# Dense attention: the first quad's weighing moved into the next step, the output path one quarter to one step later

### What is the reference?

```python
att = jnp.einsum('bhqd,bhkd->bhqk', qp, kp) * (1.0 / jnp.sqrt(jnp.float32(hd)))
att = jnp.where(m, att, jnp.float32(-1000000000.0))   # causal, and a mask
att = jax.nn.softmax(att, axis=-1)
y = jnp.einsum('bhqk,bhkd->bhqd', att, vp)
y = y.transpose(0, 2, 1, 3).reshape(Bn, Tq, Cn)
return y @ Wo + bo
...
x = _layernorm(x + _L0_xattn_ref(ctx_1024, x, ctx_1024, mask_BxSxS2_bf1, ...), axis=-1)
...
x = _layernorm(x + _L1_attn_ref(x, L1_attn_Wq, L1_attn_bq, ...), axis=-1)
```

### Which lines change?

In the stages over all keys the weighing of a batch's first quad moves from quarter 3 to quarter 0 of the next step, ahead of the second quad's, and the transposes of the raw output follow it there instead of standing at the end of quarter 3 of the step before. The rest of the output goes a quarter later: division and transpose of the output in quarter 1, its copy on ScalarE behind the exponentials of quarter 1, projection in quarter 2, statistics in quarter 3, the normalised output in quarter 1 of the step after. The diff, all in `attention`:

```diff
+    LATE = 1 if in_parts else 0
...
# GpSimd
-                        if q == 2 and b.within(NB):
+                        if q == 2 + LATE and b.within(NB):
 
                             wait(pool, stats_ready, b, 1, 1)
                             pool.tensor_tensor(var_eps[:], mv[:, 1:2], c.eps[:], ALU.add).then_inc(var_ready, 1)
...
# TensorE
                         b, j = (t, q - 3) if q >= 3 else (prev, q + 1)
-                        if b.within(NB):
+                        if in_parts and q == 0 and b.within(NB):
+                            weigh_v(b, 0)
+                        if b.within(NB) and not (in_parts and q == 3):
                             weigh_v(b, j)
-                        if q == 0 and prev2.within(NB) and not scrambled:
+                        if in_parts and q == 0 and prev2.within(NB):
+                            transpose_o(prev2)
+                        if q == LATE and prev2.within(NB) and not scrambled:
                             transpose_on(prev2)
-                        if q == 1 and prev2.within(NB) and not scrambled:
+                        if q == 1 + LATE and prev2.within(NB) and not scrambled:
                             project_out(prev2)
...
-                        if q == 3 and prev.within(NB):
+                        if q == 3 and prev.within(NB) and not in_parts:
                             transpose_o(prev)
...
# ScalarE, behind the exponentials of the quarter
-                        if q == (2 if scrambled else 0) and prev2.within(NB):
+                        if q == (2 if scrambled else LATE) and prev2.within(NB):
                             wait(act, ont_done, prev2, 1, 1)
...
# VectorE
-                    if q == 2 and b.within(NB):
+                    if q == 2 + LATE and b.within(NB):
                         wait(dve, y_done, b, 1, 1)
...
-                        if q == 0 and t.plus(-3).within(NB):
+                        if q == 1 and t.plus(-3).within(NB):
                             apply(t.plus(-3))
...
-                        if q == 0 and prev2.within(NB):
+                        if q == LATE and prev2.within(NB):
                             normalise(prev2)
```

### What does the profiler show before the change?

The page is one execution under the profiler, slowest core; times in us unless marked ns, Lnnn a source line. Parts: engine busy times, 40 slices in busy tenths (PEclk is TensorE's granted clock), DMA queues, the critical chain, the costliest instruction groups (busy, mean ns, idle before and its releaser), DMA issues. The chain is left out here.

```text
span 2921.6 us, 75130 instructions
## 1 busy us (share of the span) xinstructions
PE 2178.6 (75%) x24633; PEld 1413.8 (48%) x24633; DVE 2456.8 (84%) x10974; ACT 1735.8 (59%) x5608; POOL 2031.5 (70%) x2516
## 2 busy tenths in 40 slices
PE   5766676676666999699987997677776667744998
PEld 2333333333324666577764665345554444423776
DVE  7999999999994998667765887699999999895676
ACT  3444444444434888355545886688888888852444
POOL 5767767776764777455555776599889999864555
PEclk8778777778777999699997999788889998875999
DMA  2000000000002333100004332011111111101000
GB/s 68 7 9 8 9 7 9 8 9 7 9 6 77 116 116 108 34 4 8 8 12 120 109 108 77 16 20 21 21 21 22 21 21 21 20 10 37 4 12 15
DMA packets 223372, 97.68 MB, mean 33 GB/s; under 512 B 89618, under 2 KB 210084, under 8 KB 222884
## 3 DMA queue, kind: packets, MB, share of 16 engines
q1 hardware_dynamic: 222884, 92.06, 11.4%
HBM read 60.51 MB, written 31.47 MB: 31 GB/s over the span
## 5 line engine op out<-in xcount | busy, mean ns | idle before, releaser
L509 POOL TENSOR_SCALAR L_attn_keep<-L_attn_s,L_attn_top 128x128 f32<-128x128 f32 x512 | 299.8, 603 | 227.3 <-DVE L_attn_top L926 227.3
L2131 POOL TENSOR_TENSOR L_ffn_hid_lo<-L_ffn_hid,L_ffn_hid_hi 128x512 fp32r<-128x512 f32 x216 | 278.8, 1291 | 239.9 <-ACT L_ffn_hid_hi L2208 239.7
L1346 POOL TENSOR_SCALAR L_xattn_keep<-L_xattn_s,L_xattn_cut 128x128 f32<-128x128 f32 x512 | 345.6, 691 | 78.6 <-DVEq L1665 78.3
L926 DVE MAX8 L_attn_top<-L_attn_work 128x8 f32<-128x128 f32 x1536 | 340.7, 302 | 0.0
L665 PE MATMUL bank<-ident,L_attn_p 128*128 128x128 f32 x1024 | 180.6, 305 | 207.1 <-POOL L_attn_p L513 207.1
L665 PEld LDWEIGHTS bank<-ident,L_attn_p 128*128 128x128 f32 x1024 | 134.3, 155 | 352.5 <-POOL L_attn_p L513 341.8
L935 DVE MATCH_REPLACE8 L_attn_work<-L_attn_top,L_attn_work 128x128 f32<-128x128 f32 x1024 | 276.6, 300 | 0.0
L2268 DVE TENSOR_TENSOR L_ffn_prod<-L_ffn_silu,bank 128x512 f32<-128x512 f32 x216 | 148.3, 687 | 147.0 <-PE bank L2146 134.4
L2218 ACT ACTIVATE L_ffn_silu<-bank 128x512 f32<-128x512 f32 x216 | 129.1, 598 | 233.1 <-PE bank L2146 231.1
L819 ACT ACTIVATE L_attn_s<-bank 128x512 f32<-128x512 f32 x128 | 76.4, 597 | 268.7 <-PE bank L650 268.7
L1435 PE MATMUL bank<-L_xattn_k_bd,L_xattn_q 128*128 128x512 f32 x256 | 154.0, 686 | 63.1 <-POOL L_xattn_k_bd L1363 33.9
(11 more groups left out here) (325 smaller groups left out, 7550.0 us busy)
## 6 DMA issues: line engine op xcount, KB each, us to landing
L_xattn_parts<-L_xattn_split SPq DMA_DIRECT2D x32, 256.0 KB, 2.2
L_attn_parts<-L_attn_split SPq DMA_DIRECT2D x32, 256.0 KB, 2.0
L_xattn_k_st<-L_xattn_parts SPq DMA_DIRECT2D x96, 64.0 KB, 1.9
L_xattn_q_st<-L_xattn_parts SPq DMA_DIRECT2D x96, 64.0 KB, 2.0
L_attn_k_st<-L_attn_parts SPq DMA_DIRECT2D x96, 64.0 KB, 1.9
L_attn_q_st<-L_attn_parts SPq DMA_DIRECT2D x96, 64.0 KB, 2.0
x_after<-L_attn_x_new SPq DMA_DIRECT2D x64, 64.0 KB, 1.5
L_xattn_x_tok<-x_after SPq DMA_DIRECT2D x64, 64.0 KB, 1.9
```

The lines of the kernel that those rows point to most:

```text
L509: op = pool.tensor_scalar(keep[:, h, :], s_sb[:, j, h, :], least, None, ALU.is_ge)
L926: op = dve.max(top8[:, j, h, r, :], src[:, j, h, :])
L1346: op = pool.tensor_scalar(keep[:, h, :], s_sb[:, b.par, j, h, :], cut[:, j, h:h + 1], None, ALU.is_ge)
L2131: pool.tensor_tensor(hid_lo[:, n % 2, :], hid[:, n % 2, :], hid_hi[:, n % 2, :].bitcast(F32), ALU.subtract).then_inc(hid_lo_ready, 1)
```

### What were the times without the change?

| what | value |
|---|---|
| median of the runs | 2924.02 us |
| profiled execution | 2923.34 us, span 2921.6 us |
| TensorE busy | 2178.6 us, 75% |
| VectorE busy | 2456.8 us, 84% |
| ScalarE busy | 1735.8 us, 59% |
| GpSimd busy | 2031.5 us, 70% |

### What was predicted before the run?

TensorE's in-order queue was taken to set self-attention's pace, with VectorE little idle in cross-attention. Up to 20 plus up to 19 us made 39 at most; three quarters, about 30 us, gave 2894 us, range 2872 to 2922 us.

### What happened to the run time?

New time over old: 1.0027, so close to no change.

The changed kernel takes 2929.33 us (median of 9, 2924.6 to 2935.04) against 2922.54 us before (median of 9): a ratio of 1.0027, 95% interval 1.0019 to 1.0036. It is slower by about a quarter of a per cent, where 2894 us were forecast.

What follows compares the result with a forecast made beforehand.

Steps and rivals of the forecast that it cites:

- moving the first weighing behind the raw output's copy frees TensorE of 0.65 us a step: Self-attention, TensorE's queue: the first weighing's wait for ScalarE's raw-output copy, 18.1 us in 28 steps, goes; up to 20 us.
- in cross-attention VectorE is the limit: Cross-attention: VectorE idles only 15.5 us before its maxima, so removing TensorE's 18.1 us wait alone gives little.
- the normalised output shortens by 0.6 us a step: Cross-attention, VectorE: run a quarter later, the 965 ns operation avoids GpSimd's block keys; up to 19 us.
- the way to the other side: Sync queue: later output store delays keys; self-attention loses 0.6 us a step, cross-attention wins nothing, 2943 us; slower 0.11.
- the 39 us: Both attention stages: the most the change could save, up to 20 us in self-attention and up to 19 in cross-attention.
- the copy of the third quad now waits for a weighing: Attention stages: a new wait, one of three reasons for taking only three quarters of 39 us; not sized alone.
- the projection follows ScalarE more closely: Attention stages: output projection comes sooner behind ScalarE, one of three reasons for taking three quarters; not sized alone.
- self-attention's normalised output may meet the block keys: Self-attention, VectorE: the later operation may overlap GpSimd's block keys, one of three reasons for taking three quarters; not sized alone.
- The sum, 30 us less: Whole kernel: three quarters of at most 39 us, giving 2894 us; faster by over 0.3% given 0.76.

### Why was the prediction wrong?

The main cause, shown: the change put the layer norm's statistics ahead of the mask's addend (the term that VectorE computes from the mask and TensorE adds to the scores), and in cross-attention the sync queue lets the next keys' transfers wait for that addend. The prediction had this wait nowhere in its sum. The stage went from 250.5 to 262.5 us over 31 steps, and scores waited 12.8 us for the block keys (the masked keys that GpSimd makes for them) in a window of 240 us, against 1.4 us before. With the addend computed ahead of the statistics the stage took 249.6 us and the kernel 2919.2 us instead of 2929.3 us; with the mask's load, and the wait for the addend, moved to the end of the sync queue's step, 240.4 us and 2907.9 us.

- **Forecast: moving the first weighing behind the raw output's copy frees TensorE of 0.65 us a step, up to 20 us in self-attention.** The wait of 18.1 us did go, but the step that failed was to count the removed wait as saved time. The token transpose, next in the same queue, waits for the copy of the values, which ScalarE makes right after that of the raw output; it waited 17.8 us. The step fell only from 8.00 to 7.79 us and the stage by 5.0 us. With the values copied first, the usual step was 7.30 to 7.35 us and the stage 14.6 us shorter than before (233.8 against 248.4 us). So TensorE's queue did set the pace there, as forecast.
- **Forecast: in cross-attention VectorE is the limit, so TensorE's wait gives little there, but the normalised output shortens by 0.6 us a step, since it no longer meets GpSimd's block keys, for up to 19 us.** It shortened, from 965 to 383 ns, though GpSimd was then not waiting but ending another operation, and no gain of it is seen. The step that failed was to read 15.5 us of idle time before VectorE's maxima, in 240 us, as VectorE setting the pace: part of its busy time was an operation stretched beside GpSimd's work. When only the mask's load was moved, in the kernel before the change, the operation took 344 ns, VectorE's idle time grew to 26.1 us, and the usual step stayed 8.10 us, while TensorE waited 17.2 us for the raw output's copy as before. With that load moved in both kernels the change brought the usual step from 8.10 to 7.83 us, and the operation was no shorter with it (447 against 344 ns).
- **Forecast, as the way to the other side: the later store of the normalised output holds the sync queue, keys come late, and in self-attention that operation becomes 965 ns.** Late keys were right, the reason and the stage were not. With that store moved to the end the kernel took 2928.6 us and cross-attention 264.6 us, no better. In self-attention the operation takes 387 ns on the mean, and the step shortened. The mask's addend, computed on VectorE and waited for by the sync queue, was not in the prediction at all, though the queue's own waits before the change showed it first, with 61.7 us in 28 waits from 920 to 1160 us:

```profile
SPq L69 <- DVE L_xattn_m_add L1085: 61.7, 28, 3.8
```

- **Forecast: a quarter of the 39 us is lost, since the copy of the third quad now waits for a weighing, the projection follows ScalarE more closely, and self-attention's normalised output may meet the block keys.** The first cost 3.4 us of waits in cross-attention's window. The last hardly happened: 367 ns before, 387 ns after. The second was not priced by a run of its own.
- **The sum, 30 us less.** With the mask's load last and the values ahead of the raw output, the changed kernel takes 2894.05 us, 27.5 us below the kernel before as measured beside it (2921.57 us). That this is the forecast figure is luck. The mask's load last shortens the kernel before as well, by 3.0 us; half of the forecast sum rested on VectorE's shorter operation, and in this kernel, whose cross-attention is 14.1 us shorter than before, that operation is long again (762 ns).

Left open: the addend's place is what made it late, for it starts 0.8 us later while its mean length fell from 734 to 570 ns; how much its longest cases, up to 1140 ns where it meets the block keys, add to the longest steps was not separated. The values ahead of the raw output were not tried in the kernel before, so it is not shown how much of the 14.6 us needs the change.

### What carries over to other kernels?

When a wait in an in-order queue is removed, look at the entries behind it in that queue and at what they wait for: if that comes right behind the old releaser on the same engine, most of the wait can come back there, as 17.8 of 18.1 us did here. When work is moved on an engine, list what then stands behind it there and follow every waiter of that through the sync queue too; here an operation that came 0.8 us later turned a few late steps into a loss of 12 us. A nearly full engine is no proof of a limit, if some of its operations are only stretched by a neighbour.

### What did the runs show of the hardware?

The same 128x128 VectorE operation on SBUF data, the normalised output, took 339 to 1161 ns in cross-attention before the change. In one of its steps it starts at 1038.01 us, while GpSimd builds block keys until 1039.07 us, and ends at 1039.17 us. All 28 of the 32 that overlapped a GpSimd operation ended 0.08 to 0.09 us after the end of one (times as shown are rounded). After the change nearly all met only the last 0.3 us of another GpSimd operation, and their mean was 383 ns. The Trainium skill, "SBUF — State Buffer", section "SBUF: two separate sides", says that VectorE and GpSimd share one port pair as an exclusive lock: a VectorE operation in a two-port mode, or one with two SBUF inputs against a GpSimd operation that reads SBUF, and a GpSimd operation hold it for a whole instruction, and the other blocks fully. The trace agrees as to the end, which follows GpSimd's in all 28; but an operation that takes 339 ns alone and ends 0.09 us after GpSimd's has not waited with all of its work, and no run here shows which part went on, or which of the Trainium skill's cases the operation is. What was not expected is that 0.6 us a step won back from this left the step as it was.
